# Narrower chunks of gathered rows, a fourth output block kept on chip, and six gate groups in a graph-and-experts kernel

## The diff under test

Chunks are 22 columns wide instead of 34 (51 chunks instead of 33), one behind each second expert unit, with three buffers as before. The ring of expert outputs has four blocks instead of three, so 18 blocks go to HBM and back instead of 19, and the close has five slots for early blocks instead of four. The tiles of the close fall into six groups instead of five, and `part` lies in the memory of `so_x`. ScalarE takes the square roots of the first group between its first two units.

```diff
-KEEP = 3
+KEEP = 4
+MORE = 1
...
-    W = 34
+    W = 22
     chunks = GC // W
 
     units = EARLY * NE
-    at_unit = [4 + 31 * c // 10 for c in range(chunks) if 5 + 31 * c // 10 < units]
+    at_unit = [4 + 2 * c for c in range(chunks) if 5 + 2 * c < units]
...
-    RING, SLOTS_IN = 3, KEEP + 1
-
-    spans = [((EARLY - KEEP) * SUB, EARLY * SUB), (EARLY * SUB, NT), (0, 24), (24, 48), (48, (EARLY - KEEP) * SUB)]
+    RING, SLOTS_IN = 3, KEEP + MORE
+
+    kept = (EARLY - KEEP) * SUB
+    spans = [(kept, kept + 2 * SUB), (kept + 2 * SUB, NT), (0, 8), (8, 24), (24, 48), (48, kept)]
...
-        more = m.sb("z_more", [P, SUB, NE, D])
-        part = m.sb("z_part", [P, RING, SUB, D])
+        more = m.sb("z_more", [P, MORE, SUB, NE, D])
+        part = K.so_x[:].rearrange("p b c -> p (b c)")[:, 0:RING * SUB * D].rearrange("p (r j f) -> p r j f", r=RING, j=SUB)
...
-                load_early(KEEP)
+                for i in range(KEEP, SLOTS_IN):
+                    load_early(i)
...
-                for n in range(min(2, parts)):
-                    gelu(0, n)
+                gelu(0, 0)
+                roots(0)
+                gelu(0, 1)
                 for at, (kind, i) in enumerate(order):
                     for g in due(at):
-                        roots(g)
+                        if g:
+                            roots(g)
```

More of the change, by code:

```diff
@@ L2269, in outs @@
             at = i % SLOTS_IN
-            return K.keep[:, (EARLY - KEEP + at) % KEEP] if at < KEEP else more[:]
+            return K.keep[:, (EARLY - KEEP + at) % KEEP] if at < KEEP else more[:, at - KEEP]
         with nc.Block() as block:
@@ L2366, in first_part @@
                     if i >= KEEP:
-                        act.wait_ge(in_o[i % SLOTS_IN], 32 * (i // SLOTS_IN + (i % SLOTS_IN == KEEP)))
+                        act.wait_ge(in_o[i % SLOTS_IN], 32 * (i // SLOTS_IN + (i % SLOTS_IN >= KEEP)))
                     if i >= RING:
```

## The computation

```python
# edges: 131072, plus one loop for each node; HEADS = NUM_EXPERTS = 4
h = (x_flat @ W_gat).reshape(M, HEADS, NUM_EXPERTS)
e = leaky_relu((h * att_src).sum(-1)[src] + (h * att_dst).sum(-1)[dst], 0.2)
ee = exp(e - segment_max(e, dst)[dst])
alpha = ee / (segment_sum(ee, dst)[dst] + 1e-16)
agg = segment_sum(h[src] * alpha[:, :, None], dst).reshape(M, 16) + b_gat
scores = _layernorm(agg, ln_gamma, ln_beta).reshape(M, HEADS, NUM_EXPERTS).mean(1)
topk_s, topk_i = top_k(scores, 2)
w = softmax(topk_s)
for ei in range(NUM_EXPERTS):
    g = where(topk_i == ei, w, 0.0).sum(-1)
    hh = gelu(x @ W1[ei] + b1[ei])
    out = out + g[..., None] * (hh @ W2[ei] + b2[ei])
```

## The kernel as it stood

| what | value |
|---|---|
| time, median of 3 runs | 4529.32 us (4510.36 to 4531.97) |
| profiled execution: its time, its span | 4518.21 us, 4516.4 us |
| TensorE matmul busy | 3385.8 us (75%) |
| GpSimd busy | 3133.5 us (69%) |
| VectorE busy | 2489.3 us (55%) |
| last chunk of edges on VectorE: first operation, first one behind it | at 4192.06 us, at 4201.28 us |
| first gather of the close in the chain that ended last | at 4216.30 us |
| HBM traffic of the last three slices of 113 us | 115, 179, 214 GB/s |

### Profiler output for the unedited kernel

The page is one execution under the profiler, slowest core; times in us unless marked ns, Lnnn a source line. Parts: engine busy times, 40 slices in busy tenths (PEclk is TensorE's granted clock), DMA queues, the critical chain, the costliest instruction groups (busy, mean ns, idle before and its releaser), DMA issues. The chain is left out here.

```text
span 4516.4 us, 41418 instructions
## 1 busy us (share of the span) xinstructions
PE 3385.8 (75%) x11935; PEld 2249.1 (50%) x11935; DVE 2489.3 (55%) x6314; ACT 982.0 (22%) x1993; POOL 3133.5 (69%) x3120
## 2 busy tenths in 40 slices
PE   6588888888788898555555576999999999920374
PEld 3364455555455565333333374666666666610243
DVE  8747766666678667665444461343334333422476
ACT  6662222222100000000000163222222222200132
POOL 4417777777777777777777476777777777777650
PEclk9899999999988888777787556999999999965687
DMA  8454444444444654333334776443443434222578
GB/s 218 138 134 148 126 132 128 130 131 127 131 139 131 170 148 126 104 105 103 101 102 99 102 240 167 113 122 109 129 118 109 136 116 116 72 63 63 115 179 214
DMA packets 243164, 582.31 MB, mean 129 GB/s; under 512 B 69794, under 2 KB 126663, under 8 KB 238062
## 3 DMA queue, kind: packets, MB, share of 16 engines
q0 software_dynamic: 134096, 314.40, 26.5%
q1 hardware_dynamic: 108841, 265.25, 20.3%
HBM read 440.04 MB, written 139.27 MB: 128 GB/s over the span
## 5 line engine op out<-in xcount | busy, mean ns | idle before, releaser
L1044 POOL DMA_INDIRECT g_rows<-table,gcn_srcT x1664 | 1679.7, 1009 | 517.8 <-issue 485.0
L1110 PE MATMUL g_ps<-g_rows,g_hot 128*125 128x256 f32 x3328 | 1043.0, 457 | 478.2 <-issue 272.1
L1939 POOL DMA_INDIRECT n_rows<-gtab,so_own x1122 | 1091.0, 972 | 342.1 <-issue 342.1
L1382 DVE TENSOR_TENSOR acc<-acc,g_ps 125x256 f32 x1664 | 697.9, 419 | 745.5 <-PE g_ps L1110 608.4
L1110 PEld LDWEIGHTS g_ps<-g_rows,g_hot 128*125 128x125 f32 x3328 | 699.9, 224 | 788.5 <-issue 443.0
L1880 PE MATMUL p_ph<-f_xfT,f_w 128*128 128x500 f32 x1408 | 604.1, 585 | 30.3 <-DMA f_xfT<-xfT_d 30.3
L1886 PE MATMUL p_py<-f_w,f_hh 128*125 128x256 f32 x2816 | 618.6, 379 | 0.0
L1886 PEld LDWEIGHTS p_py<-f_w,f_hh 128*125 128x125 f32 x2816 | 528.5, 188 | 105.9 <-issue 28.8
L2082 DVE TENSOR_TENSOR keep<-p_py,keep 125x512 f32<-125x512 f32 x176 | 121.2, 692 | 737.1 <-PE p_py L1886 736.7
L1880 PEld LDWEIGHTS p_ph<-f_xfT,f_w 128*128 128x128 f32 x1408 | 268.6, 191 | 328.2 <-issue 322.9
L2110 ACT ACTIVATE f_hh<-p_ph,f_b 128x500 f32<-128x500 f32 x352 | 232.0, 677 | 644.8 <-PE p_ph L1880 644.5
(11 more groups left out here) (347 smaller groups left out, 3784.9 us busy)
## 6 DMA issues: line engine op xcount, KB each, us to landing
o_d<-keep SPq DMA_DIRECT2D x19, 1920.0 KB
keep<-o_d SPq DMA_DIRECT2D x14, 1920.0 KB
g_rows<-table,gcn_srcT POOLq DMA_INDIRECT x1664, 2.8
n_rows<-gtab,so_own POOLq DMA_INDIRECT x1122, 2.5
gout<-n_o SPq DMA_DIRECT2D x33, 408.0 KB
xnT_d<-a_xnT SPq DMA_DIRECT2D x25, 500.0 KB, 2.9
m_area<-xnT_d SPq DMA_DIRECT2D x25, 500.0 KB, 3.7
qT_d<-m_area SPq DMA_DIRECT2D x25, 500.0 KB, 3.0
```

The lines of the kernel that those rows point to most:

```text
L1044: pool.indirect_dma_start(out=rows[:, g % RING, j], out_offset=None, in_=K.table, in_offset=bass.IndirectOffsetOnAxis(ap=K.gcn_srcT[:, 4 * ...
L1110: mm = pe.matmul(ps[q, p % 4, b], hot[:, g % 4, 2 * j + b], rows[:, g % RING, 2 * j + b], start=True, stop=True, skip_group_check=True)
L1382: dve.tensor_tensor(a, a, ps[q, p % 4, b], ALU.add).then_inc(add_s, 1)
L1939: pool.indirect_dma_start(out=rows[:, c % 3, j], out_offset=None, in_=K.gtab, in_offset=bass.IndirectOffsetOnAxis(ap=K.gat_src[:, c * W + ...
```

## Forecast, written ahead of the run

The prediction took GpSimd's row gathers to bound the first stage, and gates and transfers to set the close. Its terms, +30 - 2.5 - 28 us, summed to about nothing: 4526 us, range 4500 to 4552.

## Timing with the edit

The kernel now needs 0.88% more time.

| | before | after |
|---|---|---|
| time, median of 5 runs | 4518.56 us (4510.36 to 4531.97) | 4557.88 us (4554.48 to 4572.29) |
| span of the profiled execution | 4516.4 us | 4556.1 us |
| row gathers, first to last | 2757.6 to 4189.4: 1431.8 us | 2758.4 to 4246.4: 1488.0 us |
| last row gather to first gather of the close | 26.9 us | 25.3 us |
| close: first gather to the end of the span | 4216.3 to 4516.4: 300.1 us | 4271.7 to 4556.1: 284.4 us |

The kernel became slower by 0.88%: ratio 1.0088, 95% interval 1.0066 to 1.011. By stages the 39.7 us between the two profiled spans are +0.8 ahead of the gathers, +56.2 in the gathers, -1.6 between them and the close, -15.7 in the close.

The account below looks back on a forecast made before the run.

Parts of the forecast that it names:

- One wait of 30 us, because three buffers now hold 66 columns: Row gathers: buffers full at 2842 us, fourth chunk waits for chunk 0 behind the sixth expert unit; +30 us, once.
- Narrower chunks change neither the number of gathers nor their pitch: Row gathers: GpSimd still issues 1,122, one every 1.276 us; only how far it may run ahead changes.
- The last chunk shorter by 2.5 us: End of the gathers: the last chunk's vector work falls from 9.2 us to about 6.5, in proportion; -2.5 us.
- The close 28 us shorter: Close: earlier gates and one block less to load, less some us for the sixth group; -28 us, between 15 and 40.
- gates of the first early tiles: Close: VectorE and late units stood for 48 gathers; now 36 are needed, 15 us sooner.
- lighter transfers: Close: one block of 2 MB less is loaded, about 10 us, and there is one more slot to load into.
- The rival that was named, stores pacing the close: Close: stores, not gates, pace it; gains only 5 us while GpSimd's wait stands: 4553 us; slower by over 0.5%, chance 0.15.

## Afterwards

### Why the prediction was wrong

It forecast about no change, 4526 us (4500 to 4552), as a sum of +30 us in the gathers, -2.5 us for a shorter last chunk and -28 us in the close; these add up to -0.5 us, which from the 4529.32 us of the page before makes 4529. The kernel went from 4518.56 to 4557.88 us. The main cause: chunks of 22 columns lengthened the stage of row gathers by 56 us, 29 us by one wait for a free buffer and 27 us by gathers that VectorE held up; a close 16 us shorter gave back less than a third.

- **One wait of 30 us, because three buffers now hold 66 columns: right.** The trace has one wait of 29.2 us. With the chunk work moved two units ahead it was 0.6 us, and the time fell by 30 us to 4527.9. What sets it is the time until the first buffer is eaten, behind the sixth expert unit: three buffers of 34 columns outlast it, three of 22 don't.
- **"Narrower chunks change neither the number of gathers nor their pitch": the step that failed.** Without the wait the pitch went from 1431.8 / 1121 = 1.277 to (1488.0 - 29.2) / 1121 = 1.301 us, 27 us over the stage. A gather that starts 0.05 to 1.06 us into VectorE's 1.22 us sum of residual and bias ends 2.03 to 2.05 us behind the sum's start, where 0.95 us is its usual length. With that sum replaced by ScalarE's copy of the residual (the bias left out) the mean gather fell from 997 to 960 ns and the time to 4514.16 us. The pitch before was no constant of the gather either: its median was 0.947 us and its mean 0.972, and the mean was taken over as if it were a property of the operation. The Trainium skill's page "SBUF — State Buffer", section "Who interferes with whom", says that a VectorE instruction with two SBUF inputs contends with a GpSimd instruction that reads SBUF. The trace agrees, as the sum reads two tiles in SBUF, the gather reads its indices there, and it ends 2.03 us behind the start of the sum. VectorE's other additions, of one input in PSUM and one in SBUF (0.69 us), are the control: all 28 gathers that started well inside one took 940 to 948 ns.
- **Why the narrower chunks are hit more often** is read from the two traces and not tested by a run. A gather is lengthened by the more, the sooner behind a sum's start it starts, and a hit shifts all later gathers, so the time from sum to sum, set by the expert units and the chunk work between them, decides where the next sum falls. With 34 columns the gathers at 66 of the 88 sums started 0.9 us or later into the sum, or within 0.03 us of its start, and lost under 0.25 us; with 22 columns the same few offsets (0.18, 0.35 and 0.76 us) come back every four units for most of the first half, and 85 of 88 sums cost a gather over 0.25 us. In the kernel before, with only the width and the units behind which the chunks stand changed, the mean gather was 997 ns and the time 53 us over, so the width with its places is the cause and the fourth block isn't. That another width would fall on better offsets wasn't tried.
- **The last chunk shorter by 2.5 us: near.** VectorE's work on it took 7.8 us instead of 9.2, and from the last row gather to the close's first it took 1.6 us less.
- **The close 28 us shorter: right in direction, too large.** It measured 15.7 us in the two profiles, good to some 6 us and just inside the 15 to 40 that were given. The forecast added 15 us, from gates of the first early tiles that need 36 gathers instead of 48, to a gain from lighter transfers. The first of the two failed: these gates began 76.4 us into the close, against 77.2. They no longer wait for gathers, but stand in VectorE's fixed order behind two kept blocks and two late units. The wait for gathers that is left ends 30 us sooner, and from there to the end the chain takes 237 us instead of 223, with 88 us of waits for output stores instead of 62. With the tiles back in five groups the last wait for gathers ended 36 us later again, and the close took 285.1 us against 284.4. So most of what shortened it came with the fourth kept block, which leaves 18 blocks to load instead of 19 and a fifth slot, and took 73 us of late units' matmuls off the chain; why these left it was not tested.
- **The rival that was named, stores pacing the close, held in this part.** That its 4553 us came near the 4557.88 measured is luck: it lacked the 27 us of slower gathers, gave the close 11 us too little and started 11 us above the 4518.56 us that five runs make.

### What to carry to other kernels

With a fixed number of buffers, a smaller chunk also shortens how far a gathering engine may run ahead: compare the buffers' columns times the pitch with the time until the consumer first frees one, and start the consumer sooner if that is later. Read minimum, median and mean of an operation that is issued a thousand times apart: here the mean over the median was the mark of meetings with another engine, and a change of that engine's rhythm changed it. Before a gain is counted for an earlier input, check that the work which needs it stands next in its engine's order: here the gates of the first early blocks lost a wait for gathers and began less than 1 us sooner.

### What the runs showed of the hardware

A gather on GpSimd (0.94 us) that starts 0.05 to 1.06 us into VectorE's sum of two SBUF tiles (125 x 1024, f32, 1.22 us) doesn't end before 2.03 us behind the start of the sum, and takes up to 1.98 us. VectorE's product of two SBUF tiles (128 x 544, 1.09 us) does the same, here in the kernel before, where the gather ends 1.86 us behind the product's start:
```profile
4110.78 1.08 DVE L2057 TENSOR_TENSOR n_x<-n_rows,n_wf 128x544 f32<-128x544 f32 x1 [0.49 <-ACT n_wf L2114]
4111.45 1.19 POOL L1939 DMA_INDIRECT n_rows<-gtab,so_own  x1 [0.30 <-issue]
```
Its additions with one input in PSUM (125 x 512, 0.69 us) don't: 28 gathers that started well inside one after the change took 940 to 948 ns. A gather already under way when a sum starts is not lengthened by it (72 in the trace before, with a longest of 0.995 us): there, one that began 0.45 us ahead of the sum at 3129.22 us took its usual time:
```profile
3128.77 0.95 POOL L1939 DMA_INDIRECT n_rows<-gtab,so_own  x1 [0.30 <-issue]
```
The sums themselves don't show it: the changed kernel's 88 took 1215 to 1226 ns, 72 of them started inside a gather. The Trainium skill's page "SBUF — State Buffer", section "SBUF: two separate sides", has the one that starts first hold the shared ports for its whole instruction. Here that fits the gather behind a sum, but not the sum behind a gather, as no sum that started inside a gather shows a longer duration. ScalarE's copy of the same 1024 elements in place of the sum left the gathers at a median of 944 ns and a mean of 960.
